# Transposes of each mixing stream's attention outputs, moved inside the products around them

## The edit

On TensorE the transposes of a stream are cut in two. The eight of part 0 (each of four pieces) are put inside the last product of the stream before, after two of its four steps; those of part 1 inside the stream's own first product, after two of its steps. The first stream of half 0 has both ahead of the dense chunks; the first stream of half 1 has both ahead of its products, as before. ScalarE and VectorE take their splits (`turned_high`, `turned_low`) in the matching places, ScalarE also the first four weight chunks of the next stream. SyncE takes one swap of values ahead of a quad of weight loads. ScalarE's `AHEAD` in the encoder steps goes from 3 to 6. The loops over streams on TensorE are unrolled. The arithmetic is the same.

```diff
             def mix_stream(n):
+                if n:
+                    swap_v(3 * n - 1)
                 mix_quads(0, n, (1,))
                 if n:
                     store_ri(0, n - 1)
-                    swap_v(3 * n - 1)
...
-            AHEAD = 3
+            AHEAD = 6
...
+            def turned_high(half, n, c):
+                for k in range(KD):
+                    act.wait_ge(turned, n * 8 + (f0 + half * (8 * N) + 4 * c + k + 1))
+                    high_part(a_hi[:, 8 * c + k, :], 1 - c, k, None)
+
+            def stream_high(half, n, i):
+                q, j = i // RING, i % RING
+                at = WO_AT + i if q < 2 else n * 8 + (INT_AT + i - 8)
+                high(n * 16 + (RAW_MIX0 + STREAM_AT[half] + i), n * 16 + (USE_MIX0 + STREAM_AT[half] + i), j, w_hi[:, j, :],
+                     lo=(late_lo[at], j))
+
             def stream(half, n, tile=None, units=False, last=False):
...
-                stream_highs(0)
-
-                for c in range(2):
-                    for k in range(KD):
-                        act.wait_ge(turned, n * 8 + (f0 + half * (8 * N) + 4 * c + k + 1))
-                        high_part(a_hi[:, 8 * c + k, :], 1 - c, k, None)
-                if not last:
-                    at_load(half, n + 1)
...
+                if n == 0:
+                    stream_highs(0)
+                    if half:
+                        turned_high(half, n, 0)
+                if n or half:
+                    turned_high(half, n, 1)
+                    if not last:
+                        at_load(half, n + 1)
...
                 stream_highs(3)
+                if units and not last:
+                    magnitudes(n * 2 + 2, 0)
+                if not last:
+                    for i in range(2):
+                        stream_high(half, n + 1, i)
+                    turned_high(half, n + 1, 0)
                 if tile is not None:
                     softmax(tile)
-                if units and not last:
-                    magnitudes(n * 2 + 2, 0)
+                if not last:
+                    for i in range(2, RING):
+                        stream_high(half, n + 1, i)
                 act.wait_ge(chunk_used, un + 20)
...
+            turned_high(0, 0, 0)
+            turned_high(0, 0, 1)
+            at_load(0, 1)
             dense_highs(0, 1, DK // 2)
...
+            def turn_att(half, n, c, free):
+
+                pe.wait_ge(at_loaded[c], n * 16 + (half * (16 * N) + 16))
+                banks(1 - c, free)
+                for k in range(KD):
+                    turn(1 - c, k, [at_in[c][:, b, k * P:(k + 1) * P] for b in range(BT)])
+
+            def stream(half, n):
...
+                early, late = range(2), range(2, KD)
+
+                if n == 0 and half:
+                    turn_att(half, n, 0, g1)
+                    turn_att(half, n, 1, g0)
+                banks(1, g1 + 4)
+                product(weight_stationary, 1, 0, True, True, cn[0], steps=early)
+                if n:
+                    turn_att(half, n, 1, g0)
+                product(weight_stationary, 1, 0, True, True, cn[0], steps=late)
...
+                product(act_stationary, 0, 4, False, True, steps=early)
+                if n < N - 1:
+                    turn_att(half, n + 1, 0, g1 + 16)
+                product(act_stationary, 0, 4, False, True, steps=late)
...
             def first_dense():
 
-                banks(1, f1)
+                turn_att(0, 0, 0, f1)
+                turn_att(0, 0, 1, f0)
+                banks(1, f1 + 4)
...
+            def turned_low(half, n, c):
                 hn = n * 16 + (h0 + half * (16 * N))
-                for c in range(2):
-                    for k in range(KD):
-                        dve.wait_ge(h_done, hn + (4 * c + k + 1))
-                        low_part(a_lo[:, 8 * c + k, :], a_hi[:, 8 * c + k, :], 1 - c, k, None)
+                for k in range(KD):
+                    dve.wait_ge(h_done, hn + (4 * c + k + 1))
+                    low_part(a_lo[:, 8 * c + k, :], a_hi[:, 8 * c + k, :], 1 - c, k, None)
...
+            def stream(half, n, pieces, turned_=False, last=False):
+
+                hn = n * 16 + (h0 + half * (16 * N))
+                if not turned_:
+                    turned_low(half, n, 1)
                 for c in range(2):
                     pieces[c]()
...
                         .then_inc(bank_free[1], 1)
+                if not last:
+                    turned_low(half, n + 1, 0)
...
+            turned_low(0, 0, 0)
+            turned_low(0, 0, 1)
             late_scores(0, 2)
             late_scores(0, 3)
             late_weights(0)
             dense(0)
...
+            turned_low(1, 0, 0)
             with dve.Fori(0, N - 1) as n:
                 streamed(n, False)
```

More of the change, by code:

```diff
@@ L1163, in _ @@
             act.dma_start(prow, post_row.broadcast_to([P, OUT])).then_inc(rows_loaded, 16)
+            def turned_high(half, n, c):
[7 more added lines that the diff above has]
+                     lo=(late_lo[at], j))
             def stream(half, n, tile=None, units=False, last=False):
-                cn = n * 16 + (RAW_MIX0 + STREAM_AT[half])
                 un = n * 16 + (USE_MIX0 + STREAM_AT[half])
@@ L1171, in stream_highs @@
                     for j in range(RING):
-                        at = WO_AT + 4 * q + j if q < 2 else n * 8 + (INT_AT + 4 * (q - 2) + j)
-                        high(cn + (4 * q + j), un + (4 * q + j), j, w_hi[:, j, :], lo=(late_lo[at], j))
-                stream_highs(0)
-                for c in range(2):
-                    for k in range(KD):
-                        act.wait_ge(turned, n * 8 + (f0 + half * (8 * N) + 4 * c + k + 1))
-                        high_part(a_hi[:, 8 * c + k, :], 1 - c, k, None)
-                if not last:
-                    at_load(half, n + 1)
+                        stream_high(half, n, 4 * q + j)
+                if n == 0:
[6 more added lines that the diff above has]
+                        at_load(half, n + 1)
                 if units:
@@ L1527, in product @@
                     last.then_inc(done, 1)
[L1529 to L1532, removed]
-                    for c in range(2):
-                        pe.wait_ge(at_loaded[c], n * 16 + (half * (16 * N) + 16))
-                        banks(1 - c, (g1, g0)[c])
-                        for k in range(KD):
[L1538 to L1552, removed]
@@ new lines, in turn_att @@
+            def turn_att(half, n, c, free):
[4 more added lines that the diff above has]
+            def stream(half, n):
+                cn = [(n * 16 + (RAW_MIX0 + STREAM_AT[half] + 4 * q), n * 64 + 16 * q, half) for q in range(4)]
+                g0, g1 = n * 12 + (f0 + half * SET0_MIX), n * 16 + (f1 + STREAM_SET1[half])
+                early, late = range(2), range(2, KD)
[7 more added lines that the diff above has]
+                product(weight_stationary, 1, 0, True, True, cn[0], steps=late)
+                banks(0, g0 + 4)
+                product(weight_stationary, 0, 8, True, True, cn[1])
+                banks(1, g1 + 8)
+                product(act_stationary, 1, 4, True, True, cn[2], False, block_done)
+                banks(0, g0 + 8)
+                product(act_stationary, 0, 8, True, False)
+                banks(1, g1 + 12)
+                product(act_stationary, 1, 8, True, True, cn[3], False, block_done)
+                product(act_stationary, 0, 4, False, True, steps=early)
+                if n < N - 1:
+                    turn_att(half, n + 1, 0, g1 + 16)
+                product(act_stationary, 0, 4, False, True, steps=late)
@@ L1687, in _ @@
             first_dense()
-            streams(0)
-            streams(1)
+            for half in range(HALVES):
+                for n in range(N):
+                    stream(half, n)
             e0, e1 = f0 + HALVES * SET0_MIX, f1 + 2 * 16 * N + 4
@@ L1981, in _ @@
             h0 = STEPS * N * KD
-            def stream(half, n, pieces):
+            def turned_low(half, n, c):
                 hn = n * 16 + (h0 + half * (16 * N))
-                for c in range(2):
-                    for k in range(KD):
-                        dve.wait_ge(h_done, hn + (4 * c + k + 1))
-                        low_part(a_lo[:, 8 * c + k, :], a_hi[:, 8 * c + k, :], 1 - c, k, None)
+                for k in range(KD):
[5 more added lines that the diff above has]
+                    turned_low(half, n, 1)
                 for c in range(2):
@@ L2027, in attention, with own_pair @@
                 return first, second, then
+            def own_pair():
+                own(2)
+                own(3)
+            turned_low(0, 0, 0)
+            turned_low(0, 0, 1)
             late_scores(0, 2)
@@ L2033, in _ @@
             for n in range(N - 1):
-                stream(0, n, attention(n))
+                stream(0, n, attention(n), n == 0)
                 late_weights(n + 1)
```

(6 more changed lines are left out.)

## The program it belongs to

```python
w = softmax(mag)
out_r = einsum('bhnm,bhmd->bhnd', w, vr)        # and out_i with vi
attn_r = out_r @ Wo_r.T + bo_r                  # 512 x 512, the same for all streams
attn_i = out_i @ Wo_i.T + bo_i
R = einsum('bnd,ned->bne', attn_r, int_Wr) - einsum('bnd,ned->bne', attn_i, int_Wi)
I = einsum('bnd,ned->bne', attn_r, int_Wi) + einsum('bnd,ned->bne', attn_i, int_Wr)
...                                             # cosines of phases between streams, sup_r, sup_i
h = relu(concatenate([z, r_x]) @ W_top1 + b_top1)   # "dense": the part of r_x
```

## Where the time went without the edit

| | us |
|---|---|
| median of 3 runs | 3085.3 (3082.65 to 3089.57) |
| the profiled execution, its own time | 3083.11 |
| its span in the trace | 3081.3 |
| TensorE matmul busy | 2905.7 (94%) |
| TensorE weight load busy | 2360.1 (77%) |
| GpSimd busy | 1436.7 (47%) |
| VectorE busy | 1418.8 (46%) |
| ScalarE busy | 942.8 (31%) |

### Profiler output for the unedited kernel

One profiled execution on the slowest core, in us unless ns is written; L12 is line 12 of the kernel. 1 busy time (PEld: TensorE's weight loads), 2 busy tenths in 40 slices (PEclk: granted clock), 3 DMA queues, 4 the chain that ended last, 5 costly groups with the idle time before them and its releaser, 6 DMA issues.

```text
span 3081.3 us, 36425 instructions
## 1 busy us (share of the span) xinstructions
PE 2905.7 (94%) x12768; PEld 2360.1 (77%) x12768; DVE 1418.8 (46%) x1658; ACT 942.8 (31%) x1526; POOL 1436.7 (47%) x1350
## 2 busy tenths in 40 slices
PE   8999999999999999999989999988999799988998
PEld 6888887788888777888877788866777577775676
DVE  0131021104012167551226655887999686766515
ACT  3244311325320223431032433003333333434224
POOL 7555513654533404737120663726889444434200
PEclk9999999999999999999999999999999899999999
DMA  8777746877764777676486778768776755544131
GB/s 263 242 230 237 235 164 201 283 234 228 244 193 166 249 230 249 197 238 193 152 273 215 240 225 254 243 213 284 254 253 206 231 181 173 180 151 138 48 98 39
DMA packets 439522, 641.34 MB, mean 208 GB/s; under 512 B 42049, under 2 KB 168001, under 8 KB 438850
## 3 DMA queue, kind: packets, MB, share of 16 engines
q1 hardware_dynamic: 322784, 421.63, 44.0%
q10 hardware_dynamic: 110594, 201.31, 19.6%
q0 software_dynamic: 5984, 16.32, 1.8%
HBM read 458.19 MB, written 180.92 MB: 207 GB/s over the span
## 4 chain that ended last, share of the span: by engine, by line
PE 64%; POOL 12%; DMA 8%; issue 6%; DVE 5%; SPq 2%; ACT 2%; ACTq 1%; POOLq 0%; DVEq 0%
PE ps L1401 20%; PE ps L1403 20%; PE ps L1402 20%; POOL pv L808 3%; POOL pv L812 3%; DMA raw<-enc_w 3%; DVE prod L1751 1%; DMA qk<-qkv_scratch 1%; DMA w_lo<-enc_lo_scratch 1%; POOL w_lo L732 1%; DVE dots L1755 1%; POOL strength L838 1%; DMA raw<-xs 1%; DMA w_lo<-late_lo_scratch 1%; PE ps L1608 1%
## 5 line engine op out<-in xcount | busy, mean ns | idle before, releaser
L981 ACT ACTIVATE w_hi<-raw 128x512 fp32r<-128x512 f32 x764 | 475.2, 630 | 1395.2 <-PE ps L1403 1123.5
L1401 PE MATMUL ps<-a_hi,w_hi 128*128 128x512 f32 x1520 | 611.8, 402 | 56.2 <-DVE a_lo L1715 21.9
L1401 PE MATMUL ps<-w_hi,a_hi 128*128 128x512 f32 x1568 | 616.8, 393 | 41.3 <-POOL w_lo L732 15.3
L732 POOL TENSOR_TENSOR w_lo<-raw,w_hi 128x512 fp32r<-128x512 f32 x304 | 394.9, 1301 | 475.8 <-ACT w_hi L981 475.4
L1402 PE MATMUL ps<-w_lo,a_hi 128*128 128x512 f32 x1568 | 613.3, 391 | 0.0
L1403 PE MATMUL ps<-w_hi,a_lo 128*128 128x512 f32 x1568 | 612.8, 391 | 0.0
L1403 PE MATMUL ps<-a_hi,w_lo 128*128 128x512 f32 x1520 | 601.5, 396 | 0.0
L1402 PE MATMUL ps<-a_lo,w_hi 128*128 128x512 f32 x1520 | 601.2, 396 | 0.0
L1401 PEld LDWEIGHTS ps<-a_hi,w_hi 128*128 128x128 f32 x1520 | 291.3, 192 | 124.8 <-issue 40.1
L1401 PEld LDWEIGHTS ps<-w_hi,a_hi 128*128 128x128 f32 x1568 | 296.0, 189 | 114.3 <-issue 27.5
L808 POOL TENSOR_TENSOR pv<-sm,vv 128x512 f32<-128x512 f32 x128 | 153.9, 1202 | 422.2 <-DVE sm L1847 341.1
(11 more groups left out here) (178 smaller groups left out, 3313.0 us busy)
## 6 DMA issues: line engine op xcount, KB each, us to landing
raw<-enc_w SPq DMA_DIRECT2D x560, 256.0 KB, 3.5
enc_lo_scratch<-w_lo SPq DMA_DIRECT2D x288, 256.0 KB, 3.5
w_lo<-enc_lo_scratch ACTq DMA_DIRECT2D x288, 256.0 KB, 3.4
qkv_scratch<-stage ACTq DMA_DIRECT2D x192, 256.0 KB, 2.5
w_lo<-late_lo_scratch ACTq DMA_DIRECT2D x168, 256.0 KB, 3.2
qk<-qkv_scratch SPq DMA_DIRECT2D x156, 256.0 KB, 5.4
raw<-xs SPq DMA_DIRECT2D x80, 256.0 KB, 3.7
late_lo_scratch<-pre_lo SPq DMA_DIRECT2D x64, 256.0 KB, 3.5
```

The costliest lines, as they stand in the source:

```text
L732: pool.tensor_tensor(lo, raw[:, j, 0:width], hi.bitcast(F32), ALU.subtract)\
L981: act.activation(dst, raw[:, j, 0:width], ACT.Identity).then_inc(hi_done, 1)
L1401: pe.matmul(out, lh, rh, start=start, stop=False)
```

## Timing with the edit

The edit hardly moved the run time (+0.39%).

The changed kernel takes 3097.51 us (median of 9 runs, 3092.82 to 3103.45) against 3085.3 us for the kernel before, measured beside it: a ratio of 1.0039, interval 1.0027 to 1.0051. It is slower by 12 us, where 20 us less were forecast.

What follows compares the result with a forecast made beforehand. GpSimd's chain was taken to bound half 0 and TensorE half 1: 5 us from half 0 plus 13 + 2.5 + 3.5 - 4 = 15 us from half 1, together 20 us, giving 3065 us, 8 in 10 between 3045 and 3084 us.

Steps and rivals of the forecast that it cites:

- GpSimd's chain decides when half 1 starts: Half 0: GpSimd finishes the attention outputs last; TensorE's gains, chiefly 10.5 us of bank waits, only lengthen half 1's 21.8 us wait.
- The swap put earlier takes away GpSimd's wait of 10.1 us for a value tile: Half 0: swapping values ahead of a quad of loads should remove GpSimd's one long wait, 10.1 us.
- Half 0's sum: Half 0: swap's gain of 10.1 us, less 5 us taken back, so half 1 starts about 5 us sooner.
- VectorE and the dense chunks pay for the early transposes: Half 0: VectorE waits for first transposes before late scores, dense chunks share DMA with an earlier attention load; 5 us back.
- In half 1 about 13 us of waits for splits and 2.5 us for banks go: Half 1, TensorE: of 17.2 us waiting for splits and 3.5 us for banks, only the first stream's wait stays.
- New holds, put at 4 us: Half 1: transposes wait for VectorE to empty their bank, and ScalarE waits for them with weights behind; costs 4 us.
- A third of 10 us of granted clock comes back: Half 1: two 80 us stretches at clock 0.91 and 0.96 lose some 10 us; fewer pauses return perhaps 3.5 us.
- The longer run ahead is worth nothing: Encoder steps: the longer run ahead was counted as nothing.
- The way to the other side: VectorE's late scores delay GpSimd beyond the swap's saving, ScalarE brings half 1's weights late: about 3095 us; slower kernel 0.10.

## Looking back

### Why the prediction was wrong

**The main cause.** The change made half 0's streams longer, and half 1 can't start before the last of them ends: half 1's first transposes came 9.2 us later, after the same wait behind TensorE's last product (21.4 us, before 21.8). In half 0 VectorE sets the pace, with GpSimd and TensorE beside it waiting in turn. The change took the single wait in which VectorE stood for freshly transposed data, once in a stream, and made two of it. The stretches from one stream's transposes to the next one's in the kernel before (us, then busy us and number of instructions of TensorE, its weight load, VectorE, ScalarE, GpSimd):

```profile
2193.60:2272.70 79.10, 73.30 (x321) 60.43 (x321) 72.91 (x71) 25.39 (x45) 63.72 (x66) 0.93 0.79 252
2272.70:2351.10 78.40, 73.00 (x321) 60.21 (x321) 72.63 (x71) 25.41 (x45) 70.51 (x72) 0.94 0.76 241
```

and in the changed kernel:

```profile
2196.70:2279.60 82.90, 71.63 (x321) 59.02 (x321) 74.52 (x71) 25.56 (x44) 76.35 (x81) 0.94 0.79 244
2279.60:2361.80 82.20, 71.26 (x321) 58.76 (x322) 72.28 (x71) 25.56 (x44) 69.72 (x74) 0.94 0.76 229
```

The time in which VectorE isn't busy grows from 6.2 and 5.8 us to 8.4 and 9.9. Before, its wait for the transposes is 3.5 us of it, as its timeline shows:

```profile
2275.24 4.87 DVE L1715 TENSOR_TENSOR a_lo<-ps,a_hi 128x512 fp32r<-128x512 f32 x8 [3.51 <-ACT a_hi L990]
```

In the changed kernel the same stream has two such waits, and one for a softmax that was 0.4 us before:

```profile
2267.14 2.48 DVE L1747 TENSOR_TENSOR a_lo<-ps,a_hi 128x512 fp32r<-128x512 f32 x4 [2.78 <-ACT a_hi L991]
...
2276.49 0.28 DVE L1867 TENSOR_REDUCE mx<-sm 128x32 f32<-128x128 f32 x1 [0.88 <-ACT sm L1006]
2280.88 2.48 DVE L1747 TENSOR_TENSOR a_lo<-ps,a_hi 128x512 fp32r<-128x512 f32 x4 [2.79 <-ACT a_hi L991]
```

Each split now waits for its own passage: VectorE or ScalarE empties a bank, TensorE transposes, ScalarE makes the high part. That is 5.6 us in place of 3.5 (7.0 us in the next stream), and the period goes from 79.1 and 78.4 us to 82.9 and 82.2 us.

Two measurements show that VectorE paces. With half of VectorE's score work left out, the new order, given its attention load behind the weights, had the shorter period (72.6 and 73.9 us against 75.6 and 75.5 in the old order): the order costs time only where VectorE has none to spare. And in the changed kernel's last stream of half 0, which loads no next outputs in front of its weights, TensorE hardly waits for weights (0.5 us at the second product) but stands for a split of VectorE's, where the kernel before has no wait:

```profile
2397.48 0.79 PE L1421 MATMUL ps<-w_hi,a_hi 128*128 128x512 f32 x1 [4.71 <-DVE a_lo L1749]
```

What makes the streams longer is shown for about half of it: with the attention load moved behind the weights the period is 1.9 us shorter (next paragraph). That the second handoff makes the 1.8 us a stream that remain is read from the gaps, and was not tried alone.

**The second cause, smaller than it looks.** The 2 MB of the next attention outputs are issued by ScalarE right in front of the low weights of the second product, which are now needed 3.6 us after their issue instead of 8. They land after 12.4 us (the median of four loads) instead of 6.5, and TensorE stands 9.9 and 9.7 us. With the 2 MB issued behind these weights the pauses were 1.3 and 1.7 us, but 6.1 and 5.3 us of waiting for VectorE came up behind them, and the period shrank by 1.4 and 1.8 us only (from 82.7 to 80.8 us on average over two traces each). So the loads were late because of what stood in front of them on their queue. The Trainium skill ("DMA: Bandwidth & Descriptors", the section on queues, rings and completion order) states that on each DMA engine a queue's descriptors are consumed in the order of the ring. The 12.4 us here agree with it.

**Step by step.**

- *GpSimd's chain decides when half 1 starts, and what TensorE loses or gains in half 0 only changes the wait there.* This failed, and it is the step that turned the sign: 5 us sooner were forecast, 9.2 us later were measured. The wait of 21.8 us named the load of attention outputs, not who made it late. GpSimd ended its values at 2418.7 us before and at 2417.6 us after. So it was done 5 us before TensorE's last product of half 0 ended (2423.6 us), and 15 us before it in the changed kernel (2433.1 us); the wait that follows is 21.8 and 21.4 us. With half 1's last attention outputs stored ahead of what half 0's last stream stores, the wait was 9.4 us at the transposes and 12.0 us at the next splits, again 21.4 together, because ScalarE's first magnitudes of half 1 need a load of what that stream stores. The chain of waits did run through GpSimd in half 0; that didn't make the wait ahead of half 1 slack for TensorE.
- *The swap put earlier takes away GpSimd's wait of 10.1 us for a value tile.* Not borne out. GpSimd's waits for value tiles came to 12.2 us before (two tiles, 10.1 and 2.1) and to 7.7 us in the changed kernel, but to 12.4 us with the swap and the longer run ahead alone. GpSimd ended 1.1 us sooner.
- *Half 0's sum, as measured.* Counted at VectorE's splits of part 1, the period of two streams grew by 3.7 and 3.8 us, the first stream's by a like 3.8 us (from its first product to the next split, 75.0 to 78.8), and 1.9 us came back from transposes ahead of the dense chunks: 9.4 us, against 9.2 at half 1's start. But these splits come two steps of a product later in a stream of the new order than in one of the old, so that part of this agreement lies in the choice of the mark. At the first matmul of a stream's third product, a place that both orders share, the changed kernel is 0.5 us ahead in the first stream and 3.5, 6.9 and 1.7 us behind in the next three. The last stream adds 7.5 us behind that place: the 4.7 us of waiting for VectorE's split, and the rest at a granted clock of 0.93 against 1.00.
- *VectorE and the dense chunks pay for the early transposes.* Right in kind. The dense chunks ended at 2116.0 us, before at 2111.3, with the DMA engines at 1.01 where they had 0.87 before, as the next attention load now falls among them. Of the transposes taken off the path there, 5.4 us, only 1.9 us were left.
- *In half 1 about 13 us of waits for splits and 2.5 us for banks go.* The first is right: inside the streams the wait for splits fell from 13.8 to 1.5 us. Of the waits for banks only 1.2 us stood inside the streams, and they went; the other 2.2 us belong to the tail's first transposes and stayed.
- *New holds, put at 4 us.* The mis-sized term. TensorE's waits for weights inside half 1's streams went from 3.8 to 23.3 us (19.4 and 3.9), 19.5 us more, which is more than all that the other terms gave. ScalarE works in order and had the transposes, the 2 MB and the magnitudes in front of the weights; with load and magnitudes both moved behind the second product's weights, the third product waited 5.1, 4.4 and 7.0 us for its own, and half 1 was 2.1 us shorter, not 10.
- *A third of 10 us of granted clock comes back.* The clock of half 1's streams was 0.95 before and 0.96 after, 3 us of 310; this term was about right. The holds ate it with the rest: the streams took 310.4 us, before 310.6. TensorE's busy time in them fell by 6.3 us (289.6 to 283.4), of which the clock explains about half; what the other half is stays open.
- *The longer run ahead is worth nothing.* Right: with the swap, and without the rest of the change, it gave a ratio of 1.0004 (0.9989 to 1.0019).
- *The way to the other side, 3095 us, with 0.10 for a slower kernel.* Its time was near the 3097.5 us measured, but half of its mechanism wasn't there: GpSimd wasn't delayed. Weights did come late in half 1, by ScalarE's order as it said, and the load in front of them, which it didn't name, had a part in it: with that load moved, the pauses of 11.7 and 7.8 us fell to 4.1 and 6.1.

**What stays open.** The stretch behind the streams, where the change alters nothing, took 332.2 us instead of 325.3. Its granted clock was 0.81, 0.98, 0.95 and 0.96 in four pieces where it was 0.85, 1.00, 0.98 and 0.96 (of 44.1, 100, 100 and some 85 us): 0.04 x 44.1 + 0.02 x 100 + 0.03 x 100 = 6.8 us, an estimate of what the lower clock cost. The eight traces (both kernels and the six variants run) bear it out: this stretch took 323.5 to 336.0 us at a mean granted clock of 0.97 to 0.93, and its length times this clock is 312 to 314 us in all of them. Why the clock was lower is open. The stretch took 329.0 to 336.0 us in four of the five kernels with the new order and 323.5 in the fifth, 325.1 to 328.9 in the three with the old one. The two profiled executions are 15.9 us apart, of which half 0 gives 9.2, half 1's streams nothing and this stretch 6.9. So of the 12 us between the medians, 9 are explained by half 0; whether the rest belongs to the change isn't settled.

### What to carry to other kernels

Before work is moved out of a wait on the engine that looks busiest, find out which engine paces the stage. Busy shares alone didn't tell here, with TensorE at 93% of a round and VectorE at 92%; leaving out part of VectorE's work and looking whether the period followed did. A second wait for an engine without time to spare can make the round longer. When a consumer is moved nearer to its loads, move the large load that stands in front of them on the same queue, and look where the wait goes next: here a pause of 10 us, once removed, was worth less than 2. Where two stages meet, check all paths across (stores, loads, and what an in-order engine has in front) before counting a wait there as slack.

### What the runs showed that was not expected

- A wait ahead of half 1 that looked like slack of 21.8 us kept its length, 21.4 us, when half 0 ended 9 us later; when the data it named came 12 us sooner, 12.0 us of it came back at the next splits.
- Unchanged code took several us more or less with the granted clock: the same tail took 323.5 us at a mean clock of 0.97 and 336.0 us at 0.93. The same pause can go either way: after a pause of TensorE of 2.9 us that ended at 2948.0 us in the changed kernel the clock fell to the lower of its two levels (1.2 instead of 2.4 GHz), and after the one of 2.8 us at the same place before (2935.1 us) it didn't.
- Four 256 KB loads, the first issued 1.4 us behind 2 MB on the same queue, landed in a median of 12.4 us, and in 6.5 us where the first came 6 us behind.
